# Router logits with the gate kernel as the stationary operand, copied back and transposed, in a fused adaLN attention and mixture-of-experts kernel

## What was changed

The logits were computed token-major: for each of four tiles of 128 tokens, `hf` was the stationary operand and the gate kernel (16 columns) the moving one, in two terms. Now the gate kernel is stationary and the 512 tokens move, in two matmuls, which gives the logits as [16, 512] in T. ScalarE copies them to `nrm` in SBUF, ahead of its other work of that slot but the gate's tanh. In the following slot TensorE transposes them back into T, 128 tokens at a time, and ScalarE's tanh reads them there. So `s_lg` counts two per batch, and `s_la` too; VectorE waits for the transposes before it writes `nrm` again. The slots of the router's later work stay as they were.

```diff
 def router_slots(b):
-    return (4, 8, 9, 11, 11, 12, 13) if b < NB else (3, 4, 5, 7, 7, 8, 9)
+    return (4, 5, 8, 9, 11, 11, 12, 13) if b < NB else (3, 4, 4, 5, 7, 7, 8, 9)
...
+            def logits_copy(n):
+                act.wait_ge(s_lg, 2 * n + 1)
+                act.copy(nrm[0:E, :], T[0:E, :]).then_inc(s_la, 1)
+
             def router_tanh(n):
-                act.wait_ge(s_lg, n + 1)
+                act.wait_ge(s_lg, 2 * n + 2)
...
                         proj_evac(b, 0)
                         proj_evac(b, 1)
+                    if 1 <= b <= NB and e == logits_at:
+                        logits_copy(b - 1)
                     if folds:
                         copy_pair(b, e, 0)
...
-                    if 1 <= b <= NB and e == logits_at:
+                    if 1 <= b <= NB and e == logits_back:
                         router_tanh(b - 1)
...
                 pe.wait_ge(s_he2, 2 * n + 2)
                 turn_bank_free()
+                for c in range(CT):
+                    mm = pe.matmul(T[0:E, :], gk_s[:, c, :], hf[:, c, :], start=(c == 0), stop=(c == CT - 1))
+                mm.then_inc(s_lg, 1)
+                turned["logits"] = 2 * n + 1
+
+            def logit_transposes(n):
+                turn_bank_free()
                 for t in range(TT):
-                    for c in range(CT):
-                        mm = pe.matmul(T[:, t * E:(t + 1) * E], hf[:, c, t * P:(t + 1) * P], gk_s[:, c, :],
-                                       start=(c == 0), stop=(c == CT - 1))
+                    mm = pe.transpose(T[:, t * E:(t + 1) * E], nrm[0:E, t * P:(t + 1) * P], ident[0:E, 0:E])
                 mm.then_inc(s_lg, 1)
-                turned["logits"] = n + 1
+                turned["logits"] = 2 * n + 2
...
                     for g in gs[1:2]:
                         scores_times_v(b, g)
+                    if 1 <= b <= NB and e == logits_back:
+                        logit_transposes(b - 1)
                     if b < NB and inner:
                         turn_inner(*inner)
...
                     if b:
+                        dve.wait_ge(s_lg, 2 * b)
                         dve.wait_ge(s_md, 2 * b)
...
                         dve.wait_ge(s_nm, NORM_STEPS * (n - 1))
+                        dve.wait_ge(s_lg, 2 * (n - 1))
...
-                dve.wait_ge(s_la, b + 1)
+                dve.wait_ge(s_la, 2 * b + 2)
```

More of the change, by code:

```diff
@@ L882, in iteration @@
                     folds = attends and e in folded
-                    logits_at = router_slots(b)[0]
+                    logits_at, logits_back = router_slots(b)[0:2]
                     if step:
@@ L1007, in turn_inner @@
                     pe.wait_ge(s_mc, 2 * b + ROWS_SLOT.index(e) + 1)
-                if e == router_slots(b)[3] and ranks_at(b):
+                if e == router_slots(b)[4] and ranks_at(b):
                     pe.wait_ge(s_rp, ROUTE_OPS * (b // 2 - 1) + RANKS_COPIED)
@@ L1045, in rank_tokens @@
                 p = b // 2 - 1
-                inner_bank_free(b, router_slots(b)[3])
+                inner_bank_free(b, router_slots(b)[4])
                 pe.wait_ge(s_rt, RT_STEPS * b)
@@ L1202, in logits @@
                 turn_bank_free()
+                for c in range(CT):
[4 more added lines that the diff above has]
+                turn_bank_free()
                 for t in range(TT):
-                    for c in range(CT):
-                        mm = pe.matmul(T[:, t * E:(t + 1) * E], hf[:, c, t * P:(t + 1) * P], gk_s[:, c, :],
-                                       start=(c == 0), stop=(c == CT - 1))
+                    mm = pe.transpose(T[:, t * E:(t + 1) * E], nrm[0:E, t * P:(t + 1) * P], ident[0:E, 0:E])
                 mm.then_inc(s_lg, 1)
-                turned["logits"] = n + 1
+                turned["logits"] = 2 * n + 2
             def iteration(b):
                 attends, more = b < NB, b + 1 < NB
-                logits_at, _, _, rank_at = router_slots(b)[0:4]
+                logits_at, logits_back, _, _, rank_at = router_slots(b)[0:5]
                 for e in range(POS):
@@ L1649, in iteration @@
                 attends, more = b < NB, b + 1 < NB
-                _, router_a, router_b, _, idx_at, te_at, wk_at = router_slots(b)
+                _, _, router_a, router_b, _, idx_at, te_at, wk_at = router_slots(b)
                 routes = b // 2 - 1 if b % 2 == 0 and 2 <= b <= NB else None
```

## What the kernel has to compute

```python
h = _layernorm(x) * (1 + ca) + sa
x = x + ga * attn(h, qkv_w, qkv_b, proj_w, proj_b)
h = _layernorm(x) * (1 + cb) + sb
x = x + gb * ffn(h, gate_kernel, gate_bias, w_gate, w_up, w_down, sw_gate, sw_up, sw_down)
# in ffn, the router; gate_kernel is [256, 16]
logits = jnp.dot(x, gate_kernel)
scores = sigmoid(logits)
scores_for_choice = scores + gate_bias      # then the best 2 of 4 groups, the best 4 experts in them
```

## Where the time went without the edit

| | |
|---|---|
| time, median of 3 runs | 2402.76 us (2395.77 to 2404.82) |
| the profiled execution | 2402.76 us, span 2400.8 us |
| TensorE busy | 2026.8 us (84%) |
| TensorE weight loads | 1160.9 us (48%) |
| VectorE busy | 1609.9 us (67%) |
| ScalarE busy | 1350.8 us (56%) |
| GpSimd busy | 1091.5 us (45%) |
| granted TensorE clock, mean | 0.923 |

### One profiled run, no edit

One profiled execution on the slowest core, in us unless ns is written; L12 is line 12 of the kernel. 1 busy time (PEld: TensorE's weight loads), 2 busy tenths in 40 slices (PEclk: granted clock), 3 DMA queues, 4 the chain that ended last, 5 costly groups with the idle time before them and its releaser, 6 DMA issues. The chain is left out here.

```text
span 2400.8 us, 34466 instructions
## 1 busy us (share of the span) xinstructions
PE 2026.8 (84%) x10224; PEld 1160.9 (48%) x10240; DVE 1609.9 (67%) x3213; ACT 1350.8 (56%) x2403; POOL 1091.5 (45%) x964
## 2 busy tenths in 40 slices
PE   4588887798989888998989988998989888897980
PEld 3124242456455545555454545555455545456660
DVE  5547585748667686768767686757767685747542
ACT  1465666566766656666666665665667656551110
POOL 1011125200436456273726465273727465827676
PEclk8597888899999999999999999999999999999995
DMA  2747506152544537272644537281645437334664
GB/s 90 176 97 247 99 29 139 56 127 74 148 141 129 151 93 196 80 184 70 169 128 128 151 93 201 74 191 63 168 130 147 124 96 206 94 99 145 188 167 96
DMA packets 229406, 311.25 MB, mean 130 GB/s; under 512 B 28512, under 2 KB 205024, under 8 KB 222320
## 3 DMA queue, kind: packets, MB, share of 16 engines
q1 hardware_dynamic: 143728, 183.18, 29.1%
q0 software_dynamic: 33280, 75.53, 11.9%
q10 hardware_dynamic: 52224, 50.34, 6.5%
HBM read 169.95 MB, written 138.48 MB: 128 GB/s over the span
## 5 line engine op out<-in xcount | busy, mean ns | idle before, releaser
L836 ACT ACTIVATE pt<-S 128x512 f32<-128x512 f32 x1024 | 548.4, 601 | 85.9 <-PE S L1119 76.0
L823 ACT ACTIVATE pt<-S 128x1024 bf16<-128x1024 f32 x384 | 386.7, 1028 | 130.3 <-PE S L1095 117.1
L1095 PE MATMUL S<-ks,qs 96*128 96x512 bf16 x1024 | 327.6, 427 | 116.1 <-DVE mx L1353 60.1
L972 PE MATMUL GU<-w_s,hT 128*128 x1376 | 344.1, 395 | 11.4 <-ACT hT L790 8.1
L1119 PE MATMUL S<-qs,ks 98*128 98x512 bf16 x1024 | 323.6, 390 | 34.7 <-ACT pt L836 22.3
L647 POOL DMA_INDIRECT hs<-rows,idx x256 | 258.5, 1010 | 145.7 <-issue 74.8
L618 POOL TENSOR_TENSOR pt<-pt,parts 128x512 f32<-128x512 f32 x32 | 42.0, 1312 | 616.4 <-ACT parts L859 616.4
L1368 DVE TENSOR_TENSOR pt<-pt 128x2048 bf16<-128x2048 bf16 (+3 forms) x384 | 309.7, 806 | 9.3
L972 PEld LDWEIGHTS GU<-w_s,hT 128*128 128x128 f32 x1376 | 266.7, 199 | 59.9 <-issue 21.5
L1304 DVE SCALAR_TENSOR_TENSOR ff<-ff,GU 128x256 f32<-128x256 f32 x234 | 97.9, 418 | 280.2 <-ACT ff L783 279.2
L1131 PE MATMUL S<-pt,v_s 128*32 128x512 f32 x2048 | 282.7, 623 | 0.0
(11 more groups left out here) (187 smaller groups left out, 3201.3 us busy)
## 6 DMA issues: line engine op xcount, KB each, us to landing
hin<-hs SPq DMA_DIRECT2D x192, 256.0 KB
ys<-yst ACTq DMA_DIRECT2D x192, 256.0 KB
part_rows<-parts SPq DMA_DIRECT2D x64, 384.0 KB, 2.7
qs<-part_rows SPq DMA_DIRECT2D x192, 128.0 KB
ks<-part_rows SPq DMA_DIRECT2D x192, 128.0 KB
hs<-yst SPq DMA_DIRECT2D x8, 1536.0 KB, 13.5
xl<-x SPq DMA_DIRECT2D x16, 512.0 KB, 4.1
xa<-x SPq DMA_DIRECT2D x16, 512.0 KB, 3.9
```

The source lines that it names most:

```text
L823: act.activation(tiles_b[e % 2][:, 2 * j:2 * j + 2, :], S4[:, lo:lo + 2, :], ACT.Copy).then_inc(s_ra, 1)
L836: act.activation(pt[:, g % 2, j, :], S[s % 3], ACT.Exp, scale=SM_SCALE).then_inc(s_ex, 1)
L972: mm = pe.matmul(gate_ups[gate_up_bank(n)][:, t * C:(t + 1) * C], tokens[t][c], w_s[:, bass.ds(weights_at[n][t] + c * C, C)], start=(c == ...
L1095: mm = pe.matmul(banks[j], qs[0:ROWS, h, q * P:(q + 1) * P], ks[0:ROWS, h, :], start=True, stop=True)
```

## Expected

The prediction took slot 4's fixed-order handing of score banks between TensorE and ScalarE as the bound, with TensorE waiting for ScalarE's copies. Delays of 13 x 0.85 + 2 x 1.6 = 14 us gave 2416 us, from 2403 to 2427.

## Timing with the edit

Run time went up by 0.6%.

| | before | changed |
|---|---|---|
| time, median | 2402.76 us (7 runs, 2390.25 to 2408.18) | 2415.95 us (7 runs, 2410.31 to 2420.02) |
| ratio, 95% interval | | 1.006 [1.0036, 1.0086] |
| TensorE busy | 2026.8 us | 2026.7 us |
| TensorE weight loads | 1160.9 us | 1133.4 us |
| ScalarE busy | 1350.8 us | 1356.7 us |

The changed kernel is slower by 13.2 us; by the interval of the ratio it is 8.6 to 20.7 us. Its first profiled execution must not be compared by its span or by TensorE's busy time: it had the highest granted clock of all its executions (0.932; the seven timed ones 0.922 to 0.929) and was 7 us faster than the fastest of them. A second profile of the same kernel, taken with the experiments, has a span of 2414.6 us at 0.927, and TensorE busy for 2036.8 us.

A forecast was written before the change was run, and what follows sets the result against it.

The forecast's parts named there:

- The logits on TensorE save next to nothing: Slot 4, TensorE: 4 passes of 512 columns take about 1.85 us, against 1.86 us for the 16 old short passes.
- The transposes cost nothing: Slot 5, TensorE: four small transposes fall into a 0.64 us idle wait; two full ones took 0.41 us there.
- The delay of 0.85 us per iteration: Slot 4, 13 batches: the logits copy ahead of the first score copy makes the second score copy start 0.85 us later.
- The two iterations without a down-projection: Slot 4, batches 1 and 2: the second score copy starts at 214.15 and not 212.58, 1.6 us later.
- The count of iterations: Batches 1 to 15 lose time, 13 by 0.85 us and 2 by 1.6 us; batch 16 has no scores and gives nothing.
- the sum of 14 us: Whole kernel: 13 x 0.85 + 2 x 1.6 = 14 us of added time.
- Passed on and not swallowed: Slots behind slot 4: being in the same fixed order, they pass on most of the 0.85 or 1.6 us delay.
- the strongest way to no loss: Behind slot 5: waits on the maxima or VectorE swallow the delay, lighter weight loads leave about 2400 us; no own chance given.
- The chances: Whole kernel: faster by over 0.5% 0.06, within 0.5% 0.42, slower by over 0.5% 0.52.

## Looking back

### Why the prediction was right

**Main cause.** In slot 4, ScalarE now copies the logits to SBUF ahead of its first copy of attention scores, so this score copy waits for the end of the logits, and TensorE waits for it in turn: from the start of the logits to the next score matmul 3.47 us instead of 2.65 in iterations 3 to 14 and instead of 1.71 in iterations 1 and 2. Up to the slot's gate-up matmuls the delay is 0.86 us in each of the twelve and 1.87 us in each of the two, so 12 x 0.86 + 2 x 1.87 = 14.1 us. Measured are 13.2 us, between 8.6 and 20.7, and 19.5 us, between 13.2 and 29.7, when both kernels were measured again: the sum lies in both intervals, and that it comes so near the first number is luck. With only this copy moved behind the first score copy, and all of the new matmuls, transposes and copies still there, the kernel took 2396.26 us against 2397.8 for the kernel before on the same chip, while the changed kernel took 2417.29 there. (Up to the gate-up the delay is 0.23 us in every one of these iterations with the copy moved. That accounts for about 11 of the 21 us between the two; the rest is not explained.) With the old logits and no new work, but their reader on ScalarE put ahead of the score copy, it took 2405.85 us.

**The logits on TensorE save next to nothing: right.** I had put 4 passes of 512 columns at 1.85 us by the projection's passes, against 1.86 for the 16 short ones. They took 1.89. The weight loads did get lighter (1160.9 to 1133.4 us over the span), but TensorE's busy time did not fall: 2026.8 us before, 2026.7 and 2036.8 us in the two profiles of the changed kernel.

**The transposes cost nothing: right.** I had put the four small transposes of the following slot into a wait of TensorE. They took 0.42 us and fell into a wait for VectorE, which shrank from 0.64 to 0.29 us in iteration 6.

**The delay of 0.85 us per iteration: right, in the iterations where it acts.** I had strung up the end of the logits, the logits copy, the score copy and the next score matmul, and put the copy behind these, and TensorE's work that waits for it, 0.85 us later. The logits copy took 0.57 us, the idle time in front of the score matmul was 0.52, and the stretch behind, up to the first rotary part copy, came 0.86 us later wherever the clock was the same in both traces. Of it 0.82 is the interval from the logits to the next score matmul, and about 0.09 came ahead of that, as the logits start 0.96 us after the slot's score matmuls and not 0.87; the small rest was caught up.

**The two iterations without a down-projection: right in kind, too low.** I had said 1.6 us; the delay up to the gate-up was 1.87. One term was too small: I had put about 0.4 us from the score matmul's start to the next score copy, where the sum for the other iterations has 0.60 and the trace 0.64 (211.02 to 211.66). Another 0.09 us is the later start of the logits.

**The count of iterations: one step missed.** I had counted iteration 15 with the rest. It loses nothing, for there the first score copy waits for VectorE in either kernel. Timeline of the changed kernel's second profile:

```profile
2062.09 6.78 DVE L1381 TENSOR_TENSOR pt<-pt 128x2048 bf16<-128x2048 bf16 x4
...
2068.71 0.57 ACT L871 COPY nrm<-T 16x512 f32<-16x512 f32 x1 [2.30 <-PE T L1210]
2068.91 0.42 DVE L1387 TENSOR_REDUCE mx<-pt 128x8 f32<-128x256 bf16 x1
...
2069.42 1.02 ACT L823 ACTIVATE pt<-S 128x1024 bf16<-128x1024 f32 x1
```

VectorE's fold, whose buffer the score copy writes, took 6.78 us there and ended at 2068.87, and its last reduction at 2069.33. The logits copy, done at 2069.28, stood in its shadow. In the kernel before the score copy waits for the same reduction:

```profile
2051.58 1.02 ACT L823 ACTIVATE pt<-S 128x1024 bf16<-128x1024 f32 x1 [3.02 <-DVE mx L1374]
```

From the logits to the next score matmul this iteration takes 3.82 us before and 3.72 or 3.73 in the changed kernel. So the sum of 14 us was right in part because two errors offset each other: one iteration too many (0.85 us), and two that were each put 0.27 us too low.

**Passed on and not swallowed: right.** This was the strongest way to no loss. The way would have been that later waits, which end at times of their own, absorb the delay. They did not: about 20 us behind the logits the changed kernel was still 0.86 us late, and with the logits copy doubled another 0.59 us came through there in the iterations with the same clock; that kernel took 2427.94 us, 10.7 above the changed one. That this is so because the slots behind are a chain of score copies, score matmuls and gate-ups in a fixed order is read from the timelines; no run took the chain apart.

The chances were less sure than the mechanism deserved. The ratio's interval starts at 1.0036, so the edge of half a per cent lies inside it; that part of the doubt was the measurement's.

### What to carry to other kernels

When work moves to another engine, what counts is the place in that engine's order more than its length: a 0.57 us copy cost 0.86 us, and 1.87 us where the slot held less other work, because it made a copy behind it wait for a matmul block that it used to run beside, and one place further back it cost nothing that could be measured. Look in the trace for what ran beside the producer; whatever is put between must not hold that back. A block of matmuls bound by weight loads isn't made shorter by swapping the operands if the streamed columns then take as long as the loads did (16 passes in 1.86 us, 4 passes in 1.89).

### What the runs showed of the hardware

- A pause of TensorE of a microsecond or more was sometimes followed by the lower clock, at a second price. With the logits copy doubled, TensorE waited 1.11 us in iterations 3 to 14 and 2.17 us in iterations 1 and 2, and the granted clock fell to 0.50 for 3.4 us about 6 us behind the start of the logits in 5 of the twelve and in both of the two; in one of these stretches eight gate-up passes took 3.40 us and not 1.89. With the old logits and their reader put ahead, the same followed the waits of 1.46 and 1.23 us in iterations 1 and 2 (5.5 and 4.2 us behind the logits). But the changed kernel waited 1.58 us in its iterations 1 and 2, and in neither of its two profiles did the clock fall within 12 us. So the pause alone does not decide it, and its cause stays open. The Trainium skill, "TensorE: Matmul & The Clock Gate", section "What's actually happening", gives 1.2 and 2.4 GHz as the two levels; the granted clock of 0.50 and 1.00 in these stretches agrees.
- VectorE's fold of bf16 tiles (four operations) took 2.73 us in iteration 6 and 6.78 in iteration 15, where GpSimd's own tensor operations ran beside it:

```profile
2062.56 2.95 POOL L629 TENSOR_TENSOR rows<-rows,both 128x1024 f32<-128x1024 f32 x1 [14.42 <-PE T L1144]
...
2065.60 2.67 POOL L632 TENSOR_TENSOR rows<-rows,both 128x1024 f32<-128x1024 f32 x1
```

The Trainium skill, "SBUF — State Buffer", section "SBUF: two separate sides", says that VectorE (with two SBUF inputs) and a GpSimd operation that reads SBUF take a shared pair of ports in turn, each for a whole instruction. The two GpSimd operations took 5.62 us together and the fold 4.05 us longer, which fits, but no run here took them away, so it is argued and not shown.
- A weight load of 16 float32 columns took 97 ns and one of 128 took 192, so an eighth of the columns still cost half of the time.
